# A new engine order table, GpSimd joins mixed in among its gathers, and a third buffer in the attention pass

### Which function is being tuned?

```python
edge_index = jnp.stack([src, dst])
x = _layernorm(x + _L0_gnn_ref(x, edge_index, W, att_src, att_dst, bias))      # three GAT layers, 4 heads, ELU after each
x = _layernorm(x + _L1_gnn_ref(x, src, dst, W, b))                             # SAGE: [x, mean of messages] @ W.T + b
x = _layernorm(x + _L2_gnn_ref(x, weight, self_loop, bias, edge_index, edge_type_8, 100000))  # 8 relations, ReLU
x = _layernorm(x + _L3_gnn_ref(x, src, dst, Wq, bq, Wk, bk, Wv, bv, Wo, bo))   # edge softmax attention, 8 heads
# GAT layer:
h = (x @ W_i).reshape(n, H, C)
e = leaky_relu(es[src] + ed[dst])
alpha = exp(e - segment_max(e)[dst]) / segment_sum(...)[dst]
out = segment_sum(alpha[:, :, None] * h[src], dst) + b_i        # self loops are added to the edges
# attention:
scores = clip(einsum('ehd,ehd->eh', q[dst], k[src]) / sqrt(D), -5, 5)
out = (segment_sum(exp(scores) * v[src], dst) / z) @ Wo.T + bo
```

### Which lines change?

It has four parts. All strings of `ORDER` are new. In the two gather passes GpSimd's string has dense joins among the gathers from the third (second GAT layer) or second one (third GAT layer) on; before, 33 and 15 chunks of gathers stood ahead of the first join. The attention pass has three buffers of each kind instead of two (the two PSUM banks of its output stay two), and its strings interleave three chunks. The wait for the norm of the chunk before stands ahead of the statistics, not of the shift.

Joins of the dense line in each pass, counted in GpSimd's strings:

| pass | before | after |
|---|---|---|
| first rows | 41 | 39 |
| softmax, sums of GAT layer 1, positions | 6, 33, 0 | 7, 24, 1 |
| gathers, softmax, sums of layer 2 | 7, 7, 25 | 21, 5, 18 |
| gathers, softmax, sums of layer 3 | 15, 7, 21 | 22, 5, 18 |
| SAGE | 21 | 20 |
| relations | 13 | 16 |

```diff
 # gathers ahead of the second GAT layer
         "gpsimd":
-            "ABCDEFGHIJKLMNOPQRSTABCDEFGHIJKLMaNObPQRcSTdABeCDEfFGgHI",
+            "ABClDEmFGHnIoJKpLMqNOPQrRSstTABaCDEbFGcHIdJKLeMfNOPgQRhSTAiBjCDEkFlGHI",
...
 # gathers ahead of the third GAT layer
         "gpsimd":
-            "ABCDEFGHIJKLMNOtPQaRSbTABcCDdEFeGHfIJKgLMhNOiPQRjSTkABlCDEmFGnHI",
+            "ApBCqDErFGsHIJtKLaMbNOPcQRSdTAeBfCDgEFGHhIJijKLMkNOPlQRmSTnABoCDpEFGqHI",
...
 # relations
         "gpsimd":
-            "ABCDEFGHIdeJKLMfNOPQgRSThABiCDEjFGHkIlJKLMmNOPQnRSoTApBCDEFGHI",
+            "ABabCDEFGHIcJKLMNdOPQReSTAfBCDgEFGhHIiJKjLMNOPkQRSlTABCmDEnFGoHIp",
...
@@ class Norm
     def stats_of(self, dve, c, s, rows):
+        if c:
+            dve.wait_ge(self.normed[0], self.normed.at(0, c - 1, s))
...
     def shift_of(self, dve, c, s, mask=None):
         dve.wait_ge(self.powered[0], self.powered.at(0, c, s))
-        if c:
-            dve.wait_ge(self.normed[0], self.normed.at(0, c - 1, s))
...
 AHEAD = 6
+DEEP = 3
...
@@ def att_pass
-    Y, R = take(2, T, D), take(4, T, D)
-    F, Q, G, K, X, V, S, Z, N0, O = (take(2, ROWS) for _ in range(10))
-    link = sb("att_link", [P, 2, ROWS], BF16)
+    Y, R = take(DEEP, T, D), take(4, T, D)
+    F, Q, G, K, X, V, S, Z, N0, O = (take(DEEP, ROWS) for _ in range(10))
+    link = sb("att_link", [P, DEEP, ROWS], BF16)
...
-        c, i, u = chunk(q), q % 2, q // 2
+        c, i, u = chunk(q), q % DEEP, q // DEEP
...
-            sp.wait_ge(flipped[0], flipped.at(0, q - 2))
+            sp.wait_ge(flipped[0], flipped.at(0, q - DEEP))
...
-        bank = ps[:, OUT + i, :]
-        if u:
+        bank = ps[:, OUT + q % 2, :]
+        if q >= 2:
             pe.wait_ge(norm.normed[0], norm.normed.at(0, q - 2))
...
             nc.vector.tensor_tensor_scan(dst[:, i, ::-1], link[:, i, ::-1], data[:, ::-1],
-                                         dst[:, 1 - i, 0:1] if q else 0.0, ALU.mult, ALU.add).then_inc(done[0], 1)
+                                         dst[:, (q - 1) % DEEP, 0:1] if q else 0.0, ALU.mult, ALU.add).then_inc(done[0], 1)
```

The start of the attention pass in GpSimd's and VectorE's strings:

```diff
         "gpsimd":
-            "ABCDEFAGBHICDJKEFLMGNHOPIJQRKSLT...
+            "ABCDEFAGBHCIDJEKFLGMHNIOJPKQLRMS...
         "vector":
-            "ABAAAAABABBABABCBBCBDCCCCDCDDCDCDEDDEDFEEEEFEFFEFEFGFF...
+            "ABCAAAAABABBABABCDBCCBCBCDECDDCDCDEFDEEDEDEFGEFFEFEFGH...
```

More of the change, by code:

```diff
@@ L44 @@
+            "mDEErEFFsnFGoGGHtHHpIaII",
         "tensor":
[L45 to L48, removed]
@@ new lines @@
+            "aabcdbAacAbAacAbdBcBdaBbaBabcabcaaCbadCabCabCdcDbcDbcebcDddDfEeEcdcEecEdFedFfgFdFdeGdeGfegehGfeGegHH"
+            "egfeHfhHefgIfgIfhgiIfIgfhgJfgJfgJigJhgjhKihKhkKhKihjLhLhjiLhiLijkiMlMijMijMikijliNjkNjNjlNmklOjkOjkk"
+            "jOkkOmklnPkPlkmPlPlmQnlQloQlnQlmnlRmmoRmRnomRmnpSmoSmnpmSnpSnnToqTnponTonToqAporoApAqoAopqoBprBppBqp"
+            "sBprqpCqrCqCqsqCrqDsqDqrrsDrtaDrErtErsrEstrEsatsFasFsFbaFstsGtbstGtaGttGatbctHatHabHadaHcaIaIbacbbId"
+            "bIcbbJdeJbJbJbcdKcecKcdKcdcKecfLcdecdLdLdfLdeMdfedeMfeMgeMegNheefNefgfNhfgNffOhiOfOfOgfhggPigPPggijh"
@@ new lines @@
+            "gPhgQhighQhQhjihQRhijhiRRijkiRikSlijikjiSjSkjSljTjmTjlTjkTjkklkAmkAkAmlAklklBmklBlnlBnmlolBlmnmCmCnm"
+            "mCompCmDomDnoDnpnqDnEonnEopnEqnoEonpooFqoFoFqroFpGpGpGsprqppGqprHpqsHpqrHqqsHqItrqIqrrsrIrIrt",
+        "scalar":
+            "aabcdbAacAAbAacAAbdBcBBdaBbaBbBacabacaCabdCCbCaCCabcDabcDDacdbdDbcDDbeEbeEEdcddEfecEEFceFcFdfcFdFFeG"
+            "degGGdefgdeGedfGGgHeHHehgfHfhHHefgIefgIIefhegIfIIgfghJigJJfgJifJJhfghfKghKKighKhgKKjihjLhkLLjiLhiLLh"
+            "ijkhMihMMijMjiMMilkjliNjjiNNkNilNNijklOjkOOkmkkjOjkOOjkmjPlPPlkmPklPPnklQlkmQQnlQlnQQomnmlRmloRRlmRm"
+            "lnoRRnmSmoSSpnpmSnnmSSpmTnmoTnTopToqnTTnoqnoApnApoAAqoAArpqoBppoBBropBopBBqrqpCqrpCCqspqCpsqCCqrDsrD"
+            "DqrqsDqrtrDqDErtErEsEsatrEEsartsFrsaFrFFsaFsFtbtGbstGGtstGastGGstabHatHHtabatHctaHaHcIIIdbabcabIdbab"
+            "IaIcJbdJJbJJJebcdbcKcebKKcdcbKdcKKecLdfecdLdcLLcdfcdLLeMfedeMMdfeMdegdMeMgeNfNhfeNgefNhfefgeNNOfhOOf"
+            "OOOigfghfgPigfgPfPPgihgPPjhQhighQhgQQghjghiQQRijhiRRRhijihkRhiRkiSjljkiSSjSikjSijSilTjTTjlTmkTTkjklj"
+            "kAkmjAAAjklmklAAlBmklBlkBnklnklBmBBmlnlmComlmClCnmCmoCCpDomDDnmonDmnpmDnDnEoEonEqnpEqoEEoonpnoFoqnFF"
+            "FnqoFFpoGporpoGGpGprqpGGqpsrHqsHHpqqprHpqsHpqHIrIIrqrsqrIrtqIIq",
@@ L68 @@
[L68 to L72, removed]
+            "aabbaaccbbaacAcbbddccddabBcaddaabCaabadbcbDbbeeceecEcdeecffcFdeddffgdgdffGeggggefhhHegeehhefIhhfgfig"
@@ new lines @@
+            "fJihfgfgiiggKhiijjhjjihLhjjkhkhjiMikklliikkjillNiklljjkjOjmmjklkmmkPkkmmlnnnnlQmnnlloollnomoRoomppmm"
+            "SpnmpmopnpnTnqqnpnoqqAoqqooproroBpqrrprrppqpssCrqssqqssqqrDttsrttrEaarttraarsaaFtsbbsstasGstbbttbbta"
+            "tHaccbaccaddaabIccddbJbcddbeebdbcKeeceeccdcffcLdeffddffdedMggefeggehheggefNhhfOgfhhfiiffgiihPgiigghg"
+            "jjgihQjjhhjjhihRkkjikkiikkiSijlllljkTjlljmmjkjlmmkAmmkklknnklmBlnnlllmnnoomCoomnmoomppmDonppnqqEnpop"
+            "nqqnonqqoFpooorprqGrprsspprqrpsspHqrqssqqrI",
@@ L76 @@
         "sync":
-            "dAAtAAAAeAafbgchAdAi",
+            "qbAAAArAAcAsdteafbAAgc",
         "tensor":
-            "btacAAAAAdaAabAcaaababdabcdbbecbdcbccbcceAAfccdfdAcAddgddeddAgAdeheefegefeegeehfegAf",
+            "srarsAAArAAtsAsbAtsssstasttbtatbtactbttaAcaAaadaaaaadbbAbAbebbcdbebcbAAccfccccdefccedcfdedfedAd",
         "scalar":
-            "acbtctAAatAatAaAaAAabacbdbdabbcadabcabcdcccbeebbbccfdfcdcddcdAcdedggdeddedefegeefegehhfegfe",
+            "rtrsAAsrAsrtArsAsrtAsAsabtatstbstatsbstatbtcatcaataataadadbabbabbaAbcedbecbbcbbccccfdcecfedcfdcedcfe"
+            "cdd",
         "gpsimd":
-            "zzzzzzbzzzzzzzzzzzzzczzzzzzzzzzzzzzzzzdzzzzzzzzzzzzzzzzzzzzzzzzzezzzzzzzzzfgzzzz",
+            "zzzzzzzzzzzzztzzzzzzzzzzzzzazzzzzzzzzzzzbzzzzzzzzzzzzzzzzzzzzczzzzzzzzzzzdzzzezzzzfz",
         "vector":
-            "tAtabtbctctabccaddaccabddacabAdAbAbAbAbAcAdAAcAdcAcAeAcedfAcAAAedeAdAeAedAdfedggffggfefggehhfeA",
+            "qArtstrrttrrsttstaasbbsaastbbsaAtaAtaAtAtAtaAbAbaAAabAaAaAacAcbddAcAcbAcbcAbAbAcbAdAdeecddeefcfeedcf"
+            "fcecffcA",
     },
@@ L89 @@
         "sync":
[L90 to L93, removed]
+            "AABBhACACBAdDBiDBCECeCEDjFDDFEfGEGEFHkFHFGIGgGIHlJHJHIKhIKJILmJLKJMnKiMKLNLjNLMOMMONoPNPNOQOkQOPpRPR"
@@ new lines @@
+            "dfegdedfeAdegAABhfABBefegCeBffgCChfiDCfDDfghgDEihgjgEEggFEghiFFghhjgGFhiGGhhkGHhjhiHHhijHIikiljiIIij"
+            "JjkIijJJijjiKJjklKKjmjLKLLknkLMkmlkMMkklnMNkmnklNNklmONlnlOOllPoOllPPlmQPmnQQmnmopmRQmRRmmnnmSRnnSSo"
+            "pqSTnonpTTnqATopqAAoorBoAoBBoproBCoppopCCppDqrCpsDDppEDrqEEqstFEqqrFFqqrsFqtGqrsqrtGGrrHaGrsHHrsIrst"
+            "HsIIsasbJIstsJJtasKJtatKKttbcKLtbtaLLtabMLacdMMabaNMabNNacabdaONbcdOObbeOPbdbcPPbcdQPcdefQQcdRcQcRRd"
+            "ecdcRScdeSSfgTSddTTedefATefeAAeegBhAefBBefgfeCBfgCCffhiDCfhfDDgfghEDgiEEghjggiFEghigFFghGhiFhGGhjihk"
@@ new lines @@
+            "HGhjHHhiikHIjikliIIijikIij",
+        "scalar":
+            "defdgefeAdgdAAAdBedAAfeBBBffgCeBBhegefCCCefhDCCfDDDgfhiDDfEgifghggEEEgFEEgjhihFFFhjgGFFghihgGgGGhGGH"
+            "hjiHHHhikjHHhIikhiijhjIIIiJjkIIijjlJJJijKiJJjkilKiKKjLjKKjLkLLjkmMLLklmkkMMMnklnMMNkmnlNNNklmONNklnl"
+            "klOOOkPlOOlPPPlmoQPPlmnlmQmQQlmnRQQommRRRnpnnmSRRmmSSSmnopSSTnopTTTnqnqATTnopqnoAAAoBooAABroBBoprpCB"
+            "BpoppoCCCoDpqCCoprDDDpEpDDrpqsEEEpqsFEEqqqrFFFrqtsFFqtGrsqrrtqGGGqHrGGqrsHHHsIrstHHrsasIaIIrsJrsIItJ"
+            "JJastKJJstbatstKKKstbKKLtbatLLLtbacMLLtactaMMMabNMMbaaNcdbNNdaONNabcbdaOOOabOOPbdcbPPPbdceQPPbcdebQQ"
+            "QcdcRQQRcdcRRdefSRRcecfSSScdTSScdTTTedefdATTedfegeAAAdeBgAAefBBBfgfheCBBefgfeCCCehfDCCfhgDDDfghiEDDf"
+            "gifgEgEEfhgiFEEghigFFFhgGhjgFFhgiGhjGGhiHGGjHhikHHhikhIHHijhkiiIIIjkIIj",
@@ L125 @@
-            "AnToTnqpAqTAHoBAqqAAoqqBBAIoBCoBpBorqCrBCpDCrrCCprrDDCpsDEpDqDpsErDEsqEFsEEqssqFEFqFqGFrFtstGFGtrGHt"
-            "GrGrtHtHGrHIsHrHaatIIHsIIIsaaI",
+            "ABdCDEfFdAGHABAdAdAeAdBgBdABCgBeBIggCeBCefCDeCgCegDhCDfhDJEfDKDfghDhfELEfhFEhiEgEiFFEMhFgGFiFigGjFGg"
+            "GHgGhGgijiNGOHHhjHIiHjHhjjHPhIkIJhjIhikIIJJkkIJKiJQJjiKKiJKLiKjKikRjLkLKjLMjLkLjlSlMMLTllMNmMkMmllnn"
+            "MNANmkONlmNnNkmnONOkBOPkOlOkPmPOClPQnPnPlmQQPDlQRlQnQlRRQmERSoRmRomSSRmSTmSnSmFopoSGTpTnoTAoTpTnpnqA"
@@ new lines @@
+            "qTAnoABnAHABpBpqABCoBIBqprroCBCJoCDoCpCoDDqCKDoEDpDqrprEpDELFEpqErEprsFsEFMFGrFqFssFNtqGtGsHqGqGrGsq"
+            "HtGHqOIHrsHtHIIrtHPIJrIsItraJaJrIQJKsJtJasKaJKRsKLsKtKasabbKSLLtbbLMtLaLtbbMMLTtMNtMcMcbNNMAaNONNacc"
+            "ddaONOBaOPaObOcacddOCPPbddPQbPcPbdQQPDbQbRQeQeRRQERcSRRceeSSRFcSTcSdScefTeSTGcTAdTfTedffdATAHBAdfAeA"
+            "fdBBgAIgBfCBeBggeCCBeCDeCgCefghhDCDhfDEghDDfhhEEDfEfFiEiEgfhiiFEFGgFiigFFgGGgFGghiGHGjjHHhGHIjHhHjhk"
+            "khIHIjjiIhkIkIijkkI",
@@ L130 @@
         "tensor":
-            "att",
+            "jjl",
         "scalar":
-            "tbta",
+            "ijlj",
+        "gpsimd":
+            "k",
```

(113 more changed lines are left out.)

264 lines of the change are left out of this document (79 added, 185 removed).

### What does the profiler show before the change?

One profiled execution on the slowest core, in us unless ns is written; L12 is line 12 of the kernel. 1 busy time (PEld: TensorE's weight loads), 2 busy tenths in 40 slices (PEclk: granted clock), 3 DMA queues, 4 the chain that ended last, 5 costly groups with the idle time before them and its releaser, 6 DMA issues. The chain is left out here.

```text
span 5074.2 us, 70785 instructions
## 1 busy us (share of the span) xinstructions
PE 4047.6 (80%) x21307; PEld 2778.9 (55%) x21307; DVE 3748.5 (74%) x9183; ACT 2851.1 (56%) x7332; POOL 2636.4 (52%) x2517
## 2 busy tenths in 40 slices
...
GB/s 47 149 154 151 150 88 115 144 136 131 175 76 61 67 168 186 188 162 68 88 79 169 166 166 156 158 184 175 176 113 122 111 113 116 111 80 77 76 74 48
DMA packets 746079, 630.68 MB, mean 124 GB/s; under 512 B 76107, under 2 KB 612003, under 8 KB 745702
## 3 DMA queue, kind: packets, MB, share of 16 engines
...
...
## 5 line engine op out<-in xcount | busy, mean ns | idle before, releaser
L1217 POOL DMA_INDIRECT edge_rows<-dram_normed_rows,list_last x588 | 585.0, 995 | 793.8 <-PE banks L1225 521.0
L724 PE MATMUL banks<-centre,line_turned 128*128 128x128 f32 x3136 | 459.4, 294 | 293.1 <-POOL line_turned L802 270.1
L807 DVE TENSOR_REDUCE line_sums<-line_elu 128x4 f32<-128x512 f32 x588 | 396.7, 677 | 334.2 <-ACT line_elu L746 331.2
L724 PEld LDWEIGHTS banks<-centre,line_turned 128*128 128x128 f32 x3136 | 417.0, 205 | 386.8 <-POOL line_turned L802 309.4
L802 POOL TENSOR_TENSOR line_turned<-line_turned,line_elu 128x512 f32<-128x512 f32 x196 | 263.5, 1345 | 578.2 <-DVE line_elu L818 562.3
L758 ACT ACTIVATE line_elu<-banks,gat_bias 128x512 f32<-128x512 f32 x588 | 399.1, 681 | 227.6 <-PE banks L691 222.4
L671 PEld LDWEIGHTS banks<-line_roots,bias_picks 128*128 128x128 f32 x3136 | 417.2, 203 | 147.9 <-ACT line_roots L739 100.8
L671 PE MATMUL banks<-line_roots,bias_picks 128*128 128x128 f32 x3136 | 454.9, 291 | 47.7 <-ACT line_roots L739 41.5
L746 ACT ACTIVATE line_elu<-banks 128x512 f32<-128x512 f32 x392 | 233.0, 594 | 455.4 <-PE banks L724 454.3
L691 PE MATMUL banks<-line_elu,gat_weights 128*128 128x512 f32 x784 | 437.4, 644 | 60.0 <-DVE line_elu L818 47.9
L796 DVE TENSOR_SCALAR line_elu<-line_elu 128x512 f32<-128x512 f32 x588 | 321.1, 549 | 186.5 <-ACT line_elu L758 184.5
...
## 6 DMA issues: line engine op xcount, KB each, us to landing
...
dram_gat_rows<-gat_rows SPq DMA_DIRECT2D x196, 264.0 KB, 3.4
line_rows<-in_x SPq DMA_DIRECT2D x196, 256.0 KB
dram_normed_rows<-edge_rows SPq DMA_DIRECT2D x196, 256.0 KB, 2.8
out<-line_turned SPq DMA_DIRECT2D x195, 256.0 KB, 2.6
...
```

The costliest lines, as they stand in the source:

```text
L724: last = self.nc.tensor.matmul(self.bank(k)[:, self.tile(j)], self.XT[:, k, self.tile(j)], self.w.centre[:, :], start=True, stop=True)
L807: self.nc.vector.tensor_reduce(self.raw[:, k, n, :], tiles_of(self.E[:, k, :]), AX.X, ALU.add).then_inc(self.reduced[n], 1)
L1217: nc.gpsimd.indirect_dma_start(dst[:, j, :], None, table, bass.IndirectOffsetOnAxis(ap=index[:, c * T + j:c * T + j + 1], axis=0)).then_in ...
```

### How fast was the old version?

| engine | busy us | share of the span |
|---|---|---|
| TensorE (PE) | 4047.6 | 80% |
| VectorE (DVE) | 3748.5 | 74% |
| ScalarE (ACT) | 2851.1 | 56% |
| GpSimd (POOL) | 2636.4 | 52% |

### Faster or slower?

The edit saved 5.0% of the run time.

The kernel after takes 4825.7 us (4821.51 to 4830.52, four runs), the kernel before 5079.02 us beside it: 253 us less, a ratio of 0.950, 95% interval 0.9484 to 0.9517. The profiled execution has a span of 4822.5 us, at a mean granted clock of 0.932 (0.901 before).

The account below looks back on a forecast made before the run. GpSimd bounds the gather passes; TensorE and VectorE bound the rest except attention. About 150 us from moved groups and 40 from attention, 190 off 5080, give 4890; 15 us less gain makes 4905 us, range 4860 to 4975.

Parts of the forecast that it names:

- The change fills these holes: Gather passes: the dense line stood still 140.9 us at a stretch; 14 and 7 more dense groups would use such time.
- Crowded passes, 26 groups at 8 us, 208 us: GAT sums, softmax passes, SAGE, first rows: 26 fewer groups, each 6.9 us in TensorE's three largest lines, about 8 in all.
- Relations, 3 groups more at 8 us, 24 us: Relations pass, bounded by TensorE (95% busy): three more dense groups would cost 3 x 8 us.
- Gather passes 28 us longer: The two gather passes: 21 more joins of 1.3 us would lengthen them by 28 us.
- The first softmax and the positions: These passes take one more dense group each; 8 us was counted for the first softmax.
- can take away those waits and no more: 54 us, of which I count 40: Attention: removing GpSimd's norm waits, 1.1 us for each of 49 chunks, would save 54 us; 40 counted.
- The third buffer: Attention pass: claimed to be what can take away GpSimd's waits for the norm, 54 us, 40 counted.
- The moved norm wait, "costs little": The moved norm wait was to cost little, since that norm is long past in most passes; no size given.
- The last 15 us taken off for strings that "seldom fit": Whole kernel: gain cut by 15 us because static strings seldom fit fully, moving 4890 to 4905 us.

### Why was the prediction right in kind and too small?

I forecast 4905 us, from 4860 to 4975; the kernel took 4825.7 us (4821.51 to 4830.52) against 5079.02 before, a ratio of 0.950 (0.9484 to 0.9517). The direction was right, and so was the cause of most of it, but the gain was 253 us where I had 174, and the time lies outside the range. No single term carries it out: the largest, the attention, was 36 us short, and the smaller ones add up in the same direction.

**The main cause** is dense work done while GpSimd gathers. In the two gather passes GpSimd needs about 1.26 us for each of 196 gathers, whatever the other engines do, and before the change it took up to 33 chunks of gathers ahead of its first join, the one step of a dense group that runs on it; TensorE waited 140.9 us at one stretch. After the change these passes hold 43 dense groups instead of 22 and last 31 us longer together, while the passes that lost 26 groups are 222 us shorter. With GpSimd's joins put back behind the same 33 and 15 chunks of gathers, and nothing else changed, the kernel took 5023.7 us: 198 us of the gain were gone, 194 of them in these two passes (284 to 418 us, 290 to 349 us). No run changed only the strings of the passes between; their own order may hold a few us that are not told apart here.

**"The change fills these holes": right, and it needs both halves.** With the joins of the kernel before placed early, but no group moved, the kernel took 5131.0 us, 53 us more than before: TensorE then stood idle for the last 80 us of the gathers for layer 3, and GpSimd's waits for joins (43.4 us there) held up its gathers. The gain comes from groups taken out of crowded passes, and the place of the joins makes room for them. In the kernel after, the 21 joins of the gathers for layer 2 start 12.3 us apart (1343.8 to 1588.8 us). The dense line needs 11.6 us a group, measured in the same pass with the joins put back (231 us for twenty). So GpSimd waits for no join in this pass, and 4.1 us in the gathers for layer 3.

**Crowded passes, 26 groups at 8 us, 208 us: slightly low.** They gave 222 us, 8.5 us a group on average, but unevenly: 10.1 us a group in the sums of layer 1, 11.2 in those of layer 2, 5.6 in those of layer 3. In the last TensorE does not bound the pass: VectorE is busy 91% of it and TensorE 72%, and VectorE's busy time fell by 16.9 us, the pass by 16.8. Over all the passes that lost groups TensorE's busy time fell by 237 us, 9.1 us a group. I had priced a group by three lines of TensorE and a guess at the rest; that 8 us came so near the 8.5 is in part luck, since the price of TensorE's work was too low and the passes did not give all of that work back. In the gathers for layer 2, where only dense groups run on TensorE, 22 groups (352 matmuls of the line with 16 a group) keep it busy 238.6 us, 10.8 us each, and VectorE 188.7 us, 8.6 us each.

**Relations, 3 groups more at 8 us, 24 us: too high.** The pass grew by 9.4 us. TensorE had 20.6 us more work, but its idle time fell from 28.6 to 17.5 us. By the strings the dense groups ran out near the fortieth of 49 chunks before, and now they reach to the last; of the 28.6 us, 16.8 stood in the last 163 us of the pass, and of the 17.5 us, 9.7 in the last 168.

**Gather passes 28 us longer: right,** 31.4 us measured. The first softmax and the positions took 5.9 us more where I had 8.

**Attention, "can take away those waits and no more: 54 us, of which I count 40": the largest miss.** The pass fell by 75.9 us, and the kernel by 76.1 us when the new attention alone was put into the kernel before (5001.7 us). This is the step that failed most, by its size. The mechanism was right: GpSimd waited for the norm, and after the change its transfers and their issue fill 512.7 of the pass's 533.5 us, where they filled 520.0 of 609.4. But I took the wait from the middle of the pass, 1.1 us a chunk, and the whole pass has 78.1 us of it: none in the first 135 us, 26.7 in my 300 us, 51.4 in the last 174. It fell to 7.6 us, and GpSimd's transfers took 8.7 us less besides (408.4 to 399.8 us busy), which makes 79 us. In my stretch GpSimd was still running ahead of the other engines: it made 206 transfers, the work of 25.75 chunks, in the time of 25. So eight transfers with their issue take 10.6 us and not 10.9, and 44.3 of the 78.1 us of waits, up to 9.5 us each, stand behind its last gather. That gather stood 514.6 us into the pass before and 497.1 us after; 58.4 of the 75.9 us came behind it, where eight chunks of scatters stood before and four do now. The cut from 54 to 40 rested on no row. "The third buffer" was also the wrong name: with three buffers and the old strings the kernel took 5083.4 us, a ratio to before of 1.0008 (0.9998 to 1.0017). The strings that interleave three chunks are what moves the norm forward, and by the code they cannot run without the third buffer, since VectorE would wait for a product that stands behind it in its own string.

**The moved norm wait, "costs little": nothing speaks against it.** No run moved it alone; the ratio of 1.0008 was measured with it moved as well.

**The last 15 us taken off for strings that "seldom fit" had no measurement either,** and nothing in the passes asks for it. TensorE's idle time in the sums of layer 2 even fell, from 46.4 to 30.9 us. Together: 36 us in the attention, these 15 us, 15 us in the relations and 14 us in the crowded passes, less 1 to 2 us in the small terms, make about 78 of the 79 us missed.

The Trainium skill, "Trainium Architecture — The Big Picture", section "Inside one NeuronCore", says that each engine has its own instruction stream and that the engines are tied only by semaphores. The traces agree: GpSimd's 131.0 us of waits for joins, in the kernel with the joins put back, stopped its gathers too, which needed nothing of the dense line.
